# A start rebuilt around larger gathers, and added products at both ends of a fused graph kernel

**Profile.** The page is one execution under the profiler, slowest core; times in us unless marked ns, Lnnn a source line. Parts: engine busy times, 40 slices in busy tenths (PEclk is TensorE's granted clock), DMA queues, the critical chain, the costliest instruction groups (busy, mean ns, idle before and its releaser), DMA issues. The chain is left out here.

```text
span 1242.3 us, 20372 instructions
## 1 busy us (share of the span) xinstructions
PE 1172.5 (94%) x6790; PEld 730.7 (59%) x6790; DVE 918.8 (74%) x3018; ACT 699.6 (56%) x1412; POOL 293.4 (24%) x346
## 2 busy tenths in 40 slices
PE   2889999999999999999999999999999999999664
PEld 1445565766666565665666576656656576655442
DVE  2767487878869697887969697896969697885533
ACT  1245557484746657474756748473755747474511
POOL 3012130304132140314123140313113131313110
PEclk8699999999999999999999999999999999999866
DMA  8551614325070613416070532507071442200000
GB/s 208 122 77 18 127 36 85 77 57 90 29 134 18 119 44 73 90 43 103 18 144 19 94 69 61 100 30 119 18 122 41 80 84 51 53 1 10 1 9 9
DMA packets 42920, 83.38 MB, mean 67 GB/s; under 512 B 7104, under 2 KB 7744, under 8 KB 42688
## 3 DMA queue, kind: packets, MB, share of 16 engines
q1 hardware_dynamic: 38208, 65.31, 25.6%
q0 software_dynamic: 4608, 16.78, 8.1%
HBM read 77.60 MB, written 20.97 MB: 79 GB/s over the span
## 5 line engine op out<-in xcount | busy, mean ns | idle before, releaser
L1047 DVE CUSTOM_DVE_ANT_0 ring<-ring,barred 128x512 f32<-128x512 f32 x512 | 346.2, 705 | 27.6 <-PE ring L662 27.1
L889 ACT ACTIVATE probs<-ring 128x512 f32<-128x512 f32 x512 | 278.0, 596 | 117.9 <-PE ring L680 115.3
L662 PE MATMUL ring<-k_pack,q_pack 65*128 65x512 f32 x512 | 248.7, 535 | 14.6 <-DMA k_pack<-bounce 11.6
L678 PE MATMUL ring<-q_pack,k_pack 66*128 66x512 f32 x512 | 240.0, 508 | 0.7 <-DVE maxima L1047 0.5
L680 PE MATMUL ring<-barred,ident 128*128 128x512 bf16 x512 | 200.6, 392 | 0.0
L1255 POOL TENSOR_TENSOR spread_mid<-moments_mid,eps_tile 128x4 f32<-128x4 f32 x64 | 20.4, 319 | 605.5 <-DVE moments_mid L1065 605.5
L662 PEld LDWEIGHTS ring<-k_pack,q_pack 65*128 65x128 f32 x512 | 97.8, 197 | 75.3 <-issue 34.9
L695 PE MATMUL C_bank<-probs,values 128*32 128x512 f32 x1024 | 123.1, 598 | 0.2 <-ACT probs L889 0.2
L678 PEld LDWEIGHTS ring<-q_pack,k_pack 66*128 66x128 f32 x512 | 99.4, 194 | 27.2 <-ACT probs L889 11.8
L960 ACT ACTIVATE agg_T<-B_bank 128x512 f32<-128x512 f32 x64 | 38.2, 596 | 133.1 <-PE B_bank L783 133.1
L680 PEld LDWEIGHTS ring<-barred,ident 128*128 128x128 bf16 x512 | 49.8, 97 | 105.7 <-issue 89.6
(11 more groups left out here) (140 smaller groups left out, 2054.0 us busy)
## 6 DMA issues: line engine op xcount, KB each, us to landing
q_pack<-bounce SPq DMA_DIRECT2D x128, 128.0 KB, 3.9
k_pack<-bounce SPq DMA_DIRECT2D x128, 128.0 KB, 5.6
codes<-adj POOLq DMA_DIRECT2D x16, 512.0 KB, 7.4
codesT<-adjT POOLq DMA_DIRECT2D x16, 512.0 KB, 5.3
x_turned<-xT SPq DMA_DIRECT2D x16, 256.0 KB, 3.1
bounce<-q_hi SPq DMA_DIRECT2D x16, 256.0 KB, 2.3
bounce<-q_lo SPq DMA_DIRECT2D x16, 256.0 KB, 2.4
bounce<-k_hi SPq DMA_DIRECT2D x16, 256.0 KB, 3.1
```

Of the source, the lines that this page charges most:

```text
L662: nc.tensor.matmul(bank_of(g, "S", n)[:, :], q_pack[0:ONE_ROW + 1, h, t * P:(t + 1) * P], k_pack[0:ONE_ROW + 1, h, :], start=True, stop=Tr ...
L678: nc.tensor.matmul(bank_of(g, "T", n)[:, :], k_pack[:, h, kt * P:(kt + 1) * P], q_pack[:, h, :], start=True, stop=False)
L889: nc.scalar.activation(probs[slot % 4][:, j, :], bank_of(g, "T", n)[:, :], ACT.Exp, scale=SCALE).then_inc(exped, 1)
L1047: nc.vector.tensor_tensor_reduce(out=bank, in0=bank, in1=barred[p][:, n % TILES, :], scale=1.0, scalar=-3e38, op0=ALU.add, op1=ALU.max, ac ...
```

**Timings so far.**

| What | Value |
|---|---|
| median of 3 runs | 1245.96 us (1245.01 to 1255.81) |
| the profiled execution | 1244.27 us, span 1242.3 us |
| mean granted clock of TensorE | 0.967 |
| TensorE busy | 1172.5 us, 94% of the span |
| VectorE busy | 918.8 us, 74% |
| ScalarE busy | 699.6 us, 56% |
| GpSimd busy | 293.4 us, 24% |

**Reference program.**

```python
x = _layernorm(x + _L0_gnn_ref(x, adj, ...))   # attention, 8 heads of 16, then a feed-forward net
x = _layernorm(x + _L1_gnn_ref(x, adj, W, a))  # graph attention
x = _layernorm(x + _L2_gnn_ref(x, ..., adj, weight, bias))  # four relations
x = _layernorm(x + _L3_gnn_ref(x, ..., adj, adj))  # two convolutions and elu
# the first layer:
allowed = (adj > 0) | (jnp.swapaxes(adj, 1, 2) > 0) | eye
qkv = x @ Wqkv.T + bqkv
scores = jnp.einsum('bhqd,bhkd->bhqk', q * scale, k)
attn = jax.nn.softmax(jnp.where(allowed[:, None], scores, -jnp.inf), axis=-1)
x1 = _layernorm(x + jnp.einsum('bhqk,bhkd->bhqd', attn, v) @ Wo.T + bo, ln1_g, ln1_b)
ff = jax.nn.relu(x1 @ W1.T + b1) @ W2.T + b2
return _layernorm(x1 + ff, ln2_g, ln2_b)
```

**Patch.**

- The bias columns and the first weights, which now include the identity, are issued first. The other weights and the bias rows are issued after the first graph's packs.
- `bounce` becomes one buffer for queries (high, low) and one for keys (high, low, high). Queries' and keys' features are reordered on the host so that a pack is gathered by two transfers of 32 partitions in place of four of 16, with four heads as one contiguous stretch. ScalarE issues the first of them for keys.
- The first graph's three projections write three PSUM banks, and no longer wait for one another.
- The first graph's adjacency load waits for the turned `x`; those of graphs 1 to 3 wait for score products of the graphs before.
- The folding of weights and rows moves from ahead of the first scores to the middle of the first graph.
- ScalarE runs one exponential before its first wait.
- TensorE multiplies a constant tile (128x512, bfloat16) into an unused bank: 6, 14 and 10 times before the first scores, and 12, 5, 27, 18 and 9 times before five pieces of the drain.
- The lists of the ramp and the drain are reordered. The steady lists are as they were.

The diff, without the reordered lists:

```diff
 ONE_ROW, SHIFT_ROW = PACK, PACK + 1
+BUSY = {('late', 'turn_h1', 0, 14): 12, ('mid', 'gat_turn', 0, 15): 5, ('late', 'agg', 0, 15): 27, ('late', 'turn_y3', 0, 15): 18, ('late', 'turn_h1', 0, 15): 9}
+WARM_UP = (6, 14, 10)
 
...
+        bounce_q = [nc.dram_tensor(f"bounce_q{i}", [2, P, NODES], F32).ap() for i in range(2)]
+        bounce_k = [nc.dram_tensor(f"bounce_k{i}", [3, P, NODES], F32).ap() for i in range(2)]
 
         def w(name, a=0, b=None):
...
 
+        def fill_pack(eng, p, group, which):
+
+            heads = slice(group * GROUP, (group + 1) * GROUP)
+            for half in range(2):
+                if which == "q":
+                    dst, src = q_pack, bounce_q[p]
+                else:
+                    dst, src = k_pack, bounce_k[p][half:half + 2]
+                eng.dma_start(dst[half * 2 * HEAD:(half + 1) * 2 * HEAD, heads, :].bitcast(F32),
+                              src.rearrange("b (d h) n -> (b d) h n", h=HEADS)[:, heads, :]).then_inc(packed[group], 16)
+
...
+        def proj_bank(g, n):
+
+            return (C_bank[:, :], B[0], B[1])[n] if first(g) else C_bank[:, :]
 
...
-            qkv = W_COLS["v"][1]
-            sp.dma_start(wts[:, 0:qkv], weights[:, 0:qkv]).then_inc(qkv_in, 16)
+            early = W_COLS["ident"][1]
+            sp.dma_start(cols[:, :], vec_cols).then_inc(qkv_in, 16)
+            sp.dma_start(wts[:, 0:early], weights[:, 0:early]).then_inc(qkv_in, 16)
             sp.dma_start(x_turned[:, :], xT[0]).then_inc(xT_loaded, 16)
-            sp.dma_start(cols[:, :], vec_cols).then_inc(qkv_in, 16)
-            sp.dma_start(rows[:, :, :].rearrange("p a b -> p (a b)"),
-                         vec_rows.partition_broadcast(P)).then_inc(rows_in, 16)
-            sp.dma_start(wts[:, qkv:], weights[:, qkv:]).then_inc(weights_in, 16)
 
             def flat(t):
...
                 if what == "bounce":
-                    for s, src in ((qk_hi, (q_hi, k_hi)[n]), (qk_lo, (q_lo, k_lo)[n])):
-                        sp.wait_ge(s, g * 2 + (n + 1))
-                        sp.dma_start(bounce[p][2 * n + (s is qk_lo)], src[:, :].bitcast(F32)).then_inc(bounced, 16)
+                    sp.wait_ge(qk_hi, g * 2 + (n + 1))
+                    if n == 0:
+                        sp.dma_start(bounce_q[p][0], q_hi[:, :].bitcast(F32)).then_inc(bounced, 16)
+                    else:
+                        sp.dma_start(bounce_k[p][0:3:2].rearrange("b p n -> p b n"),
+                                     k_hi[:, :].bitcast(F32).rearrange("p (o n) -> p o n", o=1)
+                                     .broadcast_to((P, 2, NODES))).then_inc(bounced, 16)
+                    sp.wait_ge(qk_lo, g * 2 + (n + 1))
+                    if n == 0:
+                        sp.dma_start(bounce_q[p][1], q_lo[:, :].bitcast(F32)).then_inc(bounced, 16)
+                    else:
+                        sp.dma_start(bounce_k[p][1], k_lo[:, :].bitcast(F32)).then_inc(bounced, 16)
                 if what == "pack":
                     alone(sp, bounced, g * 64 + 64)
                     if not first(g):
                         sp.wait_ge(shifted, g * 32 + (16 * (n + 1) - 32))
-                    for dst, parts in ((q_pack, (0, 0, 1, 1)), (k_pack, (2, 3, 2, 3))):
-                        for b, part in enumerate(parts):
-                            src = bounce[p][part].rearrange("(h d) n -> d h n", h=HEADS)
-                            sp.dma_start(dst[b * HEAD:(b + 1) * HEAD, n * GROUP:(n + 1) * GROUP, :].bitcast(F32),
-                                         src[:, n * GROUP:(n + 1) * GROUP, :]).then_inc(packed[n], 16)
+                    fill_pack(sp, p, n, "q")
+                    if not first(g) or n > 0:
+                        fill_pack(sp, p, n, "k")
+                    if first(g) and n > 0:
+                        sp.dma_start(wts[:, early:], weights[:, early:]).then_inc(weights_in, 16)
+                        sp.dma_start(rows[:, :, :].rearrange("p a b -> p (a b)"),
+                                     vec_rows.partition_broadcast(P)).then_inc(rows_in, 16)
                 if what == "M":
...
+            def keep_busy(src, count):
+                for _ in range(count):
+                    nc.tensor.matmul(ring[0][:, :], src[:, 0:P], src[:, 0:NODES], start=True, stop=True)
+
+            def fold_weights():
+                pe.wait_ge(weights_in, 16)
+                pe.wait_ge(gat_a_ready, 2)
+                nc.tensor.matmul(A[0][:, 0:P], bv_right, w("o"), start=True, stop=True)
+                nc.tensor.matmul(A[1][:, 0:P], w("gatT"), a_right, start=True, stop=True)
+                nc.tensor.matmul(A[1][:, P:P + 1], w("gatT"), col("a_l"), start=True, stop=True).then_inc(gat_w_psum, 1)
+
...
             def project(g, n):
                 if n == 0:
                     pe.wait_ge(xT_loaded, g * 16 + 16)
-                    if not (isinstance(g, int) and g < 2):
+                    if g == 1:
+                        pe.wait_ge(qk_lo, 1)
+                    if g >= 2:
                         pe.wait_ge(ctx_copied, g * 2 - 2)
-                    nc.tensor.matmul(C_bank[:, :], w("q"), x_turned[:, :], start=True, stop=True).then_inc(q_proj, 1)
+                    nc.tensor.matmul(proj_bank(g, n), w("q"), x_turned[:, :], start=True, stop=True).then_inc(q_proj, 1)
                 if n == 1:
-                    pe.wait_ge(qk_lo, g * 2 + 1)
-                    nc.tensor.matmul(C_bank[:, :], w("k"), x_turned[:, :], start=True, stop=True).then_inc(k_proj, 1)
+                    if not first(g):
+                        pe.wait_ge(qk_lo, g * 2 + 1)
+                    nc.tensor.matmul(proj_bank(g, n), w("k"), x_turned[:, :], start=True, stop=True).then_inc(k_proj, 1)
                 if n == 2:
-                    pe.wait_ge(qk_lo, g * 2 + 2)
-                    apply_w(C_bank[:, :], x_turned, w("v")).then_inc(v_proj, 1)
+                    if not first(g):
+                        pe.wait_ge(qk_lo, g * 2 + 2)
+                    apply_w(proj_bank(g, n), x_turned, w("v")).then_inc(v_proj, 1)
 
...
-                        pe.wait_ge(packed[h // GROUP], g * 128 + 128)
+                        pe.wait_ge(packed[h // GROUP], g * 64 + 64)
                     wait_bank(pe, g, "S", n)
                     nc.tensor.matmul(bank_of(g, "S", n)[:, :], q_pack[0:ONE_ROW + 1, h, t * P:(t + 1) * P],
...
                             pe.wait_ge(allow, g * 3 + 3)
+                    if first(g) and n == 8:
+                        fold_weights()
                     wait_bank(pe, g, "T", n)
...
+                if (role, what, n, g) in BUSY:
+                    keep_busy(barred[1][:, 0, :], BUSY[role, what, n, g])
                 if role == "next":
...
                 else:
                     late(g, p, what, n)
 
+            pe.wait_ge(warm_in, 1)
+            keep_busy(probs[3][:, 0, :].bitcast(BF16), WARM_UP[0])
             pe.wait_ge(qkv_in, 32)
             for n in range(3):
                 project(0, n)
-
-            pe.wait_ge(weights_in, 16)
-            pe.wait_ge(gat_a_ready, 2)
-            nc.tensor.matmul(A[0][:, 0:P], bv_right, w("o"), start=True, stop=True)
-            nc.tensor.matmul(A[1][:, 0:P], w("gatT"), a_right, start=True, stop=True)
-            nc.tensor.matmul(A[1][:, P:P + 1], w("gatT"), col("a_l"), start=True, stop=True).then_inc(gat_w_psum, 1)
-            pe.wait_ge(dve_consts, 4)
-            pe.wait_ge(gat_w_ready, 1)
+            pe.wait_ge(dve_consts, 2)
+            keep_busy(probs[3][:, 0, :].bitcast(BF16), WARM_UP[1])
+            pe.wait_ge(bounced, 64)
+            keep_busy(probs[3][:, 0, :].bitcast(BF16), WARM_UP[2])
             steps(pe, PE_PROGRAM, piece)
...
+                    if first(g) and n == 16:
+                        fold_weights()
                     act.wait_ge(shifted, g * 32 + (n + 1))
                     nc.scalar.activation(probs[slot % 4][:, j, :], bank_of(g, "T", n)[:, :], ACT.Exp,
...
+            act.wait_ge(pool_consts, 3)
+            nc.scalar.activation(act_first[:, :], minus_one[:, :], ACT.Exp)
             act.wait_ge(qkv_in, 32)
-            act.wait_ge(pool_consts, 3)
             for n in range(2):
                 piece("next", 0, 0, "proj", n)
             act.wait_ge(values_zeroed, 4)
             piece("next", 0, 0, "proj", 2)
-            act.wait_ge(weights_in, 16)
-            act.wait_ge(gat_w_psum, 1)
-            nc.scalar.activation(gat_right[:, :], A[1][:, 0:P], ACT.Copy)
-            nc.scalar.activation(gat_ext[:, 0:DIM], w("gat"), ACT.Copy)
-            nc.scalar.activation(gat_ext[:, DIM:DIM + 1], A[1][:, P:P + 1], ACT.Copy).then_inc(gat_w_ready, 1)
+            act.wait_ge(pack_consts, 2)
+            act.wait_ge(bounced, 64)
+            fill_pack(act, 0, 0, "k")
             steps(act, ACT_PROGRAM, piece)
 
 
         @block.vector
         def _(dve):
+            nc.vector.memset(probs[3][:, 0, :], 1.0).then_inc(warm_in, 1)
             for p in range(2):
```

(131 more changed lines are left out.)

216 lines of the change are left out of this document (91 added, 125 removed).

**Forecast.** TensorE is busy throughout the body, so time can come only from the two ends: 1246 - 13 (start's transfers) - 4 (start's clock) - 11 (drain) = 1218 us, range 1206 to 1231.

**Outcome.** Change in run time: -1.0%.

The changed kernel takes 1234.07 us (median of four runs, 1230.32 to 1238.09) against 1246.53 us before: a ratio of 0.9896, 95% interval 0.9851 to 0.9941. That is 12.5 us less where 28 were forecast. The profiled execution took 1230.45 us, span 1228.6 us, mean granted clock 0.978; TensorE was busy 1185.6 us of it.

The account below looks back on a forecast made before the run.

Parts of the forecast that it names:

- the gain of over 1%: Whole kernel: faster by over 1%, chance 0.91; within 1% 0.06, slower 0.03.
- The drain's term: Last three stretches: added products fill the idle time that lets the clock fall; 11 us less.
- the forecast's place for the fall: Drain: idle time that lets the clock fall, 6.62 us before one of the aggregations, filled by 27 added products.
- The start's transfers: Start, up to the first scores: three gains of about 3.5, 3 and 6.5 us, 13 us together.
- bias columns loaded first: Start: bias columns and first weights land ahead of the adjacency, gaining about 3.5 us.
- keys that wait for nothing: Start: keys no longer wait for the query's low part or the table load, gaining about 3 us.
- The third step: Start: larger gathers without adjacency loads beside them take some 6 us instead of 12.6, gaining about 6.5.
- the term of 6.5 us: Start: the gain of about 6.5 us from larger gathers without the adjacency loads beside them.
- The start's clock: Start: constant-tile products in TensorE's idle time let first scores and projections gain about 4 us more.

**Why the prediction was half right, and its time wrong.**

**The main cause of the 12.5 us.** The whole measured gain is the 71 products on a constant tile in the drain. Without them, and with all else of the change, the kernel took 1250.09 us, 1.0011 of the kernel before. With nothing but them the kernel before came to 0.9906 of itself; the full change is at 0.9896 (interval 0.9851 to 0.9941), so that the gain of over 1%, to which the forecast gave 0.91, is met but not clear of the noise. The drain, from graph 15's last value products to the end, took 114.3 us before, 102.1 with the change, 112.8 with these products taken out and 102.1 with nothing but them.

**The drain's term was right.** The forecast took 11 us from the work that ran at a granted clock of 0.59 to 0.76. The trace gives 12.2, of which the products account for 10.7. The mechanism is seen in one place: the 6.62 us in which TensorE waited for a low part became 5.99 us of products and 0.93 of waiting, and the aggregation's products, which had started 0.43 us apart, then started 0.22 us apart. Only the forecast's place for the fall was too narrow: it named that one wait, but in the kernel before the clock had already fallen at about 1161 and 1175 us, in shorter waits, and was back at 1185. The added products lie in five waits, in which TensorE idled 18.8 us before (3.08, 1.66, 6.62, 4.74 and 2.70) and 3.6 with the change.

**The start's transfers: a new wait was missed.** The forecast had the first scores 13 us earlier; they came 6.25 earlier. Two steps were right: bias columns loaded first (the first product 4.2 us earlier, 3.5 forecast) and keys that wait for nothing (3.4 for 3). The third step failed: "larger gathers without the adjacency loads beside them" were to take some 6 us in place of 12.6, a length that the forecast drew from no row. The loads of the next two graphs were indeed put off (from 22.2 to 28.0 us and later), but the first graph's, which had started at 1.24 us, now starts at 5.44 and lies beside the bounce through DRAM. The keys' low part took 7.4 us to land in place of 2.0, and the gathers, which wait for it, then still took 8.55 us and not 6, with the DMA engines' share at 1.03 from 20 to 30 us. With seven eighths of that adjacency left out TensorE had the low part 3.25 us after its issue and not 7.5, but the gathers took 8.7 us all the same. So the term of 6.5 us was mis-sized twice: the gathers gave 4.1 us, and the new wait ahead of them took 5.4 away. The Trainium skill says in "DMA: Bandwidth & Descriptors", section "Issuing engines are not separate DMA queues", that transfers started by different engines run on the same 16 DMA engines and interleave; this trace agrees, with 7.4 us against 2.0 for the same 256 KB beside GpSimd's loads.

**The start's clock: the step that cost most.** The forecast put 4 us on the claim that added products would keep the clock up before the first scores. They did not fill the idle time: TensorE still idled 4.70 us ahead of the last batch and 4.13 us behind it, and the clock was at the lower level from 16.5 to 57.5 us. In the profile of the kernel before it was low from 24.7 to 52. The row of shifts that the turned scores wait for also landed 4.6 us after its issue in place of 1.9. So of the 6.25 us ahead at the first scores 3.46 were left at the first turned score, and none at graph 0's last value products (77.22 us for 76.84). These two are single executions, and in others with the same starts the last mark came at 81.77 us (new start) and 83.72 (old start); that the start brought nothing rests on the ratio of 1.0011 above.

That it is the clock was shown by holding it: with more products and unchanged transfers the same mark came at 71.31 us, though the first scores started only 0.7 us earlier. In all three kernels with the clock held over graph 0 the mark lies at 70.7 to 71.9 us, in all five without at 76.2 to 83.7. The Trainium skill has the rule in "TensorE: Matmul & The Clock Gate", section "What's actually happening": "the default state is throttled, and activity releases the throttle." The rows agree with the first half: 0.50 from 20 to 50 us with the idle gaps, 1.00 with them filled. The second half they show only late: in the changed kernel the clock read 0.50 until 57.5 us, although TensorE had been busy in every microsecond from 50 on and 9.38 of 10 us from 30 to 40.

**What was not foreseen at all: a gain at the start can be lost a graph later.** With the clock held over graph 0 the 5.9 us by which its last value products came earlier were down to 1.6 at graph 1's, because the clock fell at 85 us, as it does in the changed kernel at 88, and at 105 us, where it does not there; the ratio stayed at 0.9893. Twenty-one more products in graph 1 held it at 1.00 to 120 us; that kernel took 1226.48 us, 0.9809 of the kernel before, its graph 1 at 133.69 us in place of 138.54. So a start can gain where the clock is held behind it; how much of this gain is the rebuilt start and how much the clock alone is not shown, since no run holds the clock behind the old start. What the missing 6.75 us at the first scores would have brought is open: the run without most of the first adjacency moved them by 1.5 us only.

**What to carry to other kernels.**

An earlier start is worth only what is still ahead at the entrance to the stage that sets the pace: follow it through marks (first score, first turned score, last value product of each graph), and look at the granted clock between them. Whether added products hold the clock is read from the granted clock behind them: in the drain, where 3.6 of 18.8 us in five waits were left idle, it stayed at 1.00 and they brought 10.7 us; in the start, where 8.8 of the 13.3 us ahead of the first scores were left idle, it fell and they brought nothing. A transfer that is put off to clear one wait lands beside another: list what shares the DMA engines with it at its new time.

**What the runs showed of the hardware that was not expected.**

The same start gave different marks in different executions: graph 0's last value products at 77.22 us in one profile and at 81.77 in another with the same code up to there, and the clock came back at about 57.5 us in one and 70 in the other. The old start did the same, 76.84 us and 83.72. The changed kernel's four times lie in two pairs, 1230.3 and 1230.5, 1237.7 and 1238.1 us, at mean granted clocks of 0.978 and 0.979, 0.974 and 0.969. With the clock held over graph 0 four runs lay within 0.9 us. The two longer runs left no trace, so what parts the pairs is not shown.

The recorded clock need not be the one that the products ran at. In the kernel before with only the drain's products, a stretch and a product in it read:

```profile
50.00:60.00 10.00, 10.00 (x25) 4.57 (x28) 5.30 (x15) 4.72 (x8) 0.00 (x0) 1.00 0.27 94
```
```profile
55.08 0.99 PE L683 MATMUL ring<-q_pack,k_pack 66*128 66x512 f32 x1
55.87 0.65 PE L685 MATMUL ring<-barred,ident 128*128 128x512 bf16 x1
```

The clock column says 1.00, but the mask product takes 0.65 us, as in the stretches recorded at 0.50, and not the 0.39 us of the upper level; that profile's 1.00 in the start is not to be believed. Such products ran at the lower level there until about 73 us. In the kernels with the clock held the same product takes 0.39 us where 1.00 is recorded, so their record stands.
